# Cross-attention of a perceiver block: three key/query slots, output sums folded by TensorE and scaled on ScalarE, weight quantisation in one gap of a unit

## The chip, the cores and the metric

The kernel runs on one core of a Trainium2 chip. A core has five engines with instruction streams of their own: TensorE (PE in the profile, its weight loads PEld), VectorE (DVE), ScalarE (ACT), GpSimd (POOL) and SyncE (SP), which here only issues transfers. They wait for each other on semaphores. The metric is the device time of one launch in microseconds (us), median of three runs.

## The reference, cut to what matters

```python
# x: (16, 64, 512), ctx_1024: (16, 1601, 128), mask: (64, 1601)
def xattn(q, k, v, start_pos, mask):           # k = v = ctx, 32 heads, 8 kv heads, head size 16
    scores = einsum('bsgrd,btgd->bgrst', xq, xk) / sqrt(16)
    scores = scores + mask
    probs = softmax(scores, axis=-1)
    out = einsum('bgrst,btgd->bsgrd', probs, xv)
x = x + xattn(layernorm(x), ctx_1024, ctx_1024, 0, mask)
x = x + latent_attention(layernorm(x), ...)
x = x + ffn(layernorm(x), W0, bias0, W1, bias1)
# ffn: the two weights (and the activations) are quantised to fp8 and back,
# row by row in chunks of 128, before the products
```

The change touches the first of the three sums only, and the quantisation of the ffn weights, which is done beside it.

## The kernel before, in words

The program has a preparation, the cross-attention, the projections of the latent attention, its 64 pairs of heads, and the ffn, one behind the other. The change is in the cross-attention, `phase_cross_attention`.

That stage works in 128 units, one for each batch and kv head: unit i = 8b + g. A unit has 256 query rows (4 heads by 64 positions) in two halves of 128, and 1601 context positions in 13 tiles, the last of 65. In what follows "half 0" and "half 1" are these two.

What happens to a unit, and where:

- SyncE loads its keys into `kslot` and its queries into `qslot` (`load`, L978 to L992). Keys and queries are kept as three bf16 parts each, and the product uses six pairs of parts: 96 rows. So a load is three transfers of keys (48, 32 and 16 rows) and one of queries. There are two slots. `load` of unit i waits until VectorE has read both halves of the scores of unit i - 2.
- TensorE makes the scores of a half in one PSUM region of 1601 columns (`qk`, L1320). There is one such region: the next half's scores wait until VectorE has read this one (`max_ready`).
- VectorE adds the mask, writes the result to one of four `shift` buffers and takes the row's extreme into `negmax` (`add_max`, L1411).
- GpSimd subtracts (`move`, L1212). TensorE transposes the result tile by tile into a ring of three PSUM banks (`turn`, L1333, and `turn_last`, L1343), and ScalarE takes the exponential of each bank, four tiles at a time (`exp`, L1483), seven times for a unit.
- TensorE multiplies the probabilities by the values (`pv`, L1356). 13 tiles go to four groups of 32 partitions of `opsum`, columns 0 to 255, with a column of ones that gives the row sums. ScalarE copies that to `outT` (`take`, L1488), TensorE transposes it back into the other half of the same bank, columns 256 to 511 (`back`, L1366).
- VectorE adds the four groups (`osum`, L1419), takes the reciprocal of the row sums (L1422) and multiplies (L1425) into `outslot` (`output`). SyncE stores that.

TensorE's order in step i is: half 0 of the scores of unit i, the transposes of half 0 of unit i - 1, `pv` of unit i - 2, half 1 of the scores of unit i, the transposes of half 1 and of the last tile of unit i - 1, `back` of unit i - 2. All these orders are written out by hand; nothing is scheduled by a planner.

Two things are done beside it. GpSimd splits the keys of the next batch into their three bf16 parts, one of four steps in each of the first four units of a batch (`split`, L947 to L957), stores them to DRAM behind the fourth (`store_parts`, L962: three transfers of 400 KB), and one unit later loads the keys of the batch after that (`load_ctx`, L966: 800 KB). And VectorE quantises 28 pieces of the ffn weights in nine stages (0 to 8), a piece in four units, with one share of the work behind each of the eight `add_max` of these units; stage 8 of a piece is done behind the first `add_max` of the next piece.

Of the kernel before, what the change touches and what calls it, by code (L numbers as in the profile page):

```python
# [51 lines left out]
RING = 3  # L52
STEP_UNITS = 6
# [866 lines left out]
def phase_cross_attention(nc, x, ctx_k, ctx_v, mask, w_nat, X, ident, kparts, xattn, wdeq):  # L920
    with ExitStack() as c:
# [46 lines left out]
        kslot = [sb(f"kslot{i}", [STACK, CTX_LEN + 3], BF16) for i in range(2)]  # L968
        qslot = [sb(f"qslot{i}", [STACK, 2, P], BF16) for i in range(2)]
        vslot = [sb(f"vslot{i}", [P, NT, HD + 1]) for i in range(2)]  # L970
        slot_loaded = [sem("slot_loaded0"), sem("slot_loaded1")]
# [6 lines left out]
        def load(sp, b, g, j, first, parts_in=None):  # L978
# [4 lines left out]
            if not first:  # L983
                sp.wait_ge(max_ready, 2 * i - 2)
# [16 lines left out]
        with ExitStack() as c1:  # L1001
# [34 lines left out]
            def _(sp):  # L1036
# [11 lines left out]
                for j in range(2):  # L1048
                    load(sp, 0, j, j, True)
# [124 lines left out]
        osum = sb("osum", [P, 2, HD + 1])  # L1174
# [16 lines left out]
        osum_ready, rinv_ready = sem("osum_ready"), sem("rinv_ready")  # L1191
# [4 lines left out]
        block = c.enter_context(nc.Block())  # L1196

# [49 lines left out]
        def _(sp):  # L1247
            def store(i, s):

                sp.wait_ge(o_done, i + 1)  # L1250
# [25 lines left out]
            def step(i, b, g, j, parts_in=None, old=True):  # L1276

                load(sp, b, g, j % 2, False, parts_in)
                load_v(sp, i - 1, 1 - j % 2, False)
                if old:  # L1280
                    store(i - 4, j % 2)

            def run(b, g0, piece=None, before=None, x_tile=None):

                for j in range(4):
                    step(b * KV_HEADS + g0 + j, b, g0 + j, j, (k_stored, 48 * b + 48))
                    if j == 0 and piece is not None:
                        load_piece(piece, before)
                    if j == 2 and before is not None:
                        store_piece(before)  # L1290
                    if j == 1 and x_tile is not None:
                        load_x(x_tile)

            load_piece(0, None)
            load(sp, 0, 2, 0, False)
            step(3, 0, 3, 3, None, False)
            run(0, 4, 1, 0)
            for b in range(1, BATCH):
                for g0 in (0, 4):
                    piece = (b * KV_HEADS + g0) // 4  # L1300
                    x_tile = b // 2 - 1 if b % 2 == 0 and g0 == 4 and b > 0 else None
                    run(b, g0, piece if piece < PIECES else None, piece - 1 if piece <= PIECES else None, x_tile)
# [8 lines left out]
        def _(pe):  # L1311
# [58 lines left out]
            def step(i, k, score=True, trans=True, out=True):  # L1370

                if score:
                    qk(i, k, 0)
# [180 lines left out]
```

## Time and profile before

| | before |
|---|---|
| median of three runs | 2160.55 us (2159.18 to 2163.33) |
| the profiled execution | 2158.06 us, span of its profile 2156.5 us |
| mean granted clock of TensorE | 0.970 of full speed |
| busy share of the span | PE 89%, PEld 53%, DVE 66%, ACT 37%, POOL 33% |
| busiest groups | DVE L1411 466.4 us, ACT L1483 439.2 us, POOL L1212 448.5 us |

The busy shares are means over five stages that have different limits. The page's busiest line of TensorE is one of the latent attention (L478, 462.6 us), which the change does not touch; in the cross-attention the transposes (L1333) have 405.8 us. Only the waits inside the stage say what a change in it is worth. A row of the timeline reads: start, duration, engine, line, operation, what is written and read, count; in brackets the idle time of the engine ahead of it and what ended it. Rows of the same kind that follow one another are merged.

### The profile page before, as it was taken

To read this page: it belongs to the slowest core of one execution; us is meant where nothing else is said; L and a number is where in the kernel's file an instruction comes from. 1 tells how busy PE (TensorE), PEld (TensorE's weight loads), DVE (VectorE), ACT (ScalarE), POOL (GpSimd) and SP (SyncE) were. 2 spreads that over 40 slices of the span, in tenths; PEclk is the share of its full clock that TensorE was granted. 3 is DMA by queue.
4 is the path that set the end of the run, shared out by engine and by line. 5 is a ranking of instruction groups with operands and counts; after the bars stand their busy time and mean duration, and the time that the engine had idled before them with its cause. 6 is when DMAs were issued, how large, how long until landed. Compare 5 with 4: busy or idle time off the path is not lost. (4 is left out here: it accounts for less than half of the span.)

```text
span 2156.5 us, 45699 instructions
## 1 busy us (share of the span) xinstructions
PE 1916.5 (89%) x15936; PEld 1153.1 (53%) x15936; DVE 1434.0 (66%) x2378; ACT 796.8 (37%) x1632; POOL 707.9 (33%) x670
## 2 busy tenths in 40 slices
PE   3788888888888988888979999999999999899998
PEld 3555555555555655555644555555555555445444
DVE  7787777887777877777744555555555555449875
ACT  5444444454444544444532222222222222223111
POOL 3675556665566655566420000000000000000000
PEclk9899999999999999999989999999999999899999
DMA  3332334333333323333215100110001101020000
GB/s 128 98 115 73 111 104 118 111 93 91 108 109 109 106 82 111 108 106 100 66 35 201 30 30 30 30 30 29 27 30 30 30 30 30 8 69 6 10 10 15
DMA packets 119337, 148.75 MB, mean 69 GB/s; under 512 B 49088, under 2 KB 81472, under 8 KB 119296
## 3 DMA queue, kind: packets, MB, share of 16 engines
q1 hardware_dynamic: 113152, 115.45, 18.5%
q0 software_dynamic: 6144, 32.79, 4.5%
q8 instruction: 20, 0.33, 0.1%
q14 instruction: 21, 0.17, 0.0%
HBM read 106.50 MB, written 35.40 MB: 66 GB/s over the span
## 5 line engine op out<-in xcount | busy, mean ns | idle before, releaser
L1411 DVE CUSTOM_DVE_ANT_0 shift<-scores,maskrow 128x1601 f32<-128x1601 f32 x256 | 466.4, 1822 | 218.2 <-PE scores L1320 216.9
L1483 ACT ACTIVATE probsT<-tring 128x512 f32<-128x512 f32 (+1 forms) x896 | 439.2, 568 | 409.8 <-PE tring L1333 409.6
L1212 POOL TENSOR_SCALAR shift<-shift,negmax 128x1601 f32<-128x1601 f32 x256 | 448.5, 1753 | 408.8 <-DVE negmax L1411 408.2
L478 PE MATMUL rope_ps<-xT,wslot 128*128 128x512 f32 x1024 | 462.6, 595 | 4.5 <-DMA wslot<-in_wq_rope 4.5
L1333 PE MATMUL tring<-ident,shift 128*128 128x128 f32 x3072 | 405.8, 284 | 9.9 <-POOL shift L1212 9.8
L1333 PEld LDWEIGHTS tring<-ident,shift 128*128 128x128 f32 x3072 | 349.7, 146 | 45.6 <-issue 18.3
L1320 PE MATMUL scores<-kslot,qslot 96*128 96x512 bf16 (+1 forms) x1024 | 227.9, 347 | 156.1 <-DMA qslot<-q_stackT 132.6
L478 PEld LDWEIGHTS rope_ps<-xT,wslot 128*128 128x128 f32 x1024 | 185.9, 191 | 191.1 <-issue 190.2
L459 POOL COPY vpair<-vnat 64x32 f32 (+1 forms) x256 | 52.9, 207 | 700.0 <-PE out_ps L511 646.9
L1356 PE MATMUL opsum<-probsT,vslot 128*17 128x256 f32 (+1 forms) x3328 | 249.3, 389 | 0.7 <-ACT probsT L1483 0.7
L563 DVE COPY qb<-rope_ps 64x512 f32<-64x512 f32 x128 | 88.9, 694 | 235.7 <-PE rope_ps L478 235.7
L1320 PEld LDWEIGHTS scores<-kslot,qslot 96*128 96x128 bf16 x1024 | 81.2, 99 | 305.3 <-issue 134.4
L638 ACT ACTIVATE aprobs<-aprobs 128x512 f32<-128x512 f32 x128 | 80.6, 630 | 354.8 <-DVE aprobs L573 354.8
L1356 PEld LDWEIGHTS opsum<-probsT,vslot 128*17 128x17 f32 (+1 forms) x3328 | 103.7, 99 | 106.4 <-ACT probsT L1483 21.3
L1425 DVE TENSOR_TENSOR outslot<-osum,rinv 128x32 f32<-128x32 f32 x128 | 143.0, 1117 | 13.1
L568 DVE TENSOR_REDUCE rmax<-score_ps 128x8 f32<-128x512 f32 x128 | 88.5, 692 | 94.5 <-PE score_ps L493 94.5
L633 ACT COPY qa<-rope_ps 64x512 f32<-64x512 f32 x128 | 74.0, 578 | 161.8 <-PE rope_ps L478 161.8
L1488 ACT COPY outT<-opsum 128x256 f32<-128x256 f32 x128 | 47.6, 372 | 153.1 <-PE opsum L1356 153.1
L880 PE MATMUL up_ps<-w0T,rowT 128*128 128x512 f32 (+1 forms) x256 | 101.3, 543 | 2.7 <-ACT rowT L820 2.7
L890 PE MATMUL down_ps<-w1T,hT 128*128 128x512 f32 x224 | 97.7, 593 | 1.1 <-ACT hT L822 1.1
L573 DVE TENSOR_TENSOR aprobs<-score_ps,rmax 128x512 f32<-128x512 f32 x128 | 88.6, 692 | 4.0
L501 PE MATMUL tr_ps<-ident,aprobs 128*128 128x128 f32 x512 | 77.8, 275 | 0.0
(150 smaller groups left out, 1947.0 us busy)
## 6 DMA issues: line engine op xcount, KB each, us to landing
kparts_scratch<-kpart POOLq DMA_DIRECT2D x48, 400.2 KB, 4.1
kslot<-kparts_scratch SPq DMA_DIRECT2D x128, 150.1 KB
wslot<-in_wq_rope SPq DMA_DIRECT2D x64, 256.0 KB, 2.6
vslot<-in_ctx_v SPq DMA_DIRECT2D x128, 110.5 KB, 3.3
kfull<-in_ctx_kT POOLq DMA_DIRECT2D x16, 800.5 KB, 9.1
kslot<-kparts_scratch SPq DMA_DIRECT2D x128, 100.1 KB
wdeq_scratch<-wdone SPq DMA_DIRECT2D x28, 256.0 KB, 5.5
wslots<-wdeq_scratch SPq DMA_DIRECT2D x28, 256.0 KB, 5.8
```

The costliest lines, as they stand in the source:

```text
L478: last = nc.tensor.matmul(rope_ps[half][:], wslot[s][:, ch, :], xT[:, ch, half * 512:(half + 1) * 512], start=(ch == 0), stop=(ch == DC - 1))
L563: v.tensor_copy(q_rows[1][s][ROPE:, half * 512:(half + 1) * 512], rope_ps[half][ROPE:, :]).then_inc(rope_dve[half], 1)
L573: v.tensor_tensor(probs[h][:], score_ps[h][:], rmax[h][:].rearrange("p (a o) -> p a o", o=1).to_broadcast([P, PAIRS, SEQ]), ALU.subtract). ...
L880: last = nc.tensor.matmul(up_ps[g][:, 0:hi - lo], rowT[:, i % 2, ch, :], w0T[:, ch, lo:hi], start=(ch == 0), stop=(ch == DC - 1))
L890: last = nc.tensor.matmul(down_ps[i % 2][:], hT[:, ch, :], w1T[:, ch, :], start=(ch == 0), stop=(ch == FC - 1))
L1212: g.tensor_scalar(shift[j][:, 0:CTX_LEN], shift[j][:, 0:CTX_LEN], -1.0, negmax[:, j:j + 1], ALU.mult, ALU.add).then_inc(moved, 1)
L1320: last = nc.tensor.matmul(sc_flat[:, lo:hi], qslot[s][:, h, :], kslot[s][:, lo:hi], start=True, stop=True)
L1333: last = nc.tensor.transpose(tring[:, ring_at(k + 1, chunk), q * P:(q + 1) * P], shift[j][:, at:at + P], ident[:])
L1356: last = nc.tensor.matmul(opsum[at:at + HD + 1, 0:2 * P], vslot[s][0:rows, tile, :], probsT[s][0:rows, tile, :], start=(tile < COL_TILES), ...
L1411: v.tensor_tensor_reduce(out=shift[j][:, 0:CTX_LEN], in0=sc_flat[:, 0:CTX_LEN], in1=maskrow[:], scale=-1.0, scalar=3.0e38, op0=ALU.add, op ...
L1425: v.tensor_tensor(outslot[s][:], osum[:, :, 0:HD], rinv[:].rearrange("p (a o) -> p a o", o=1).to_broadcast([P, 2, HD]), ALU.mult).then_inc ...
L1483: a.activation(dst, src, ACT.Exp).then_inc(exped, 1)
```

## The change

1. There are three slots of keys and queries instead of two (`SLOTS`), with a semaphore each. `load` of unit i waits until both halves of unit i - 3 have been read. The preparation fills three slots instead of two. SyncE's program is written again so that in its step i it loads the keys of unit i, the values of unit i - 2, and stores the output of unit i - 5; before, that was i, i - 1 and i - 4.
2. `back` is no transpose but a product with a constant matrix `fold` (128 x 17), which adds the four groups while it turns the result: 17 columns for each half come out instead of 128. VectorE makes `fold` once, ahead of the stage, and TensorE waits for it.
3. VectorE's `output` becomes `inverse`: one reciprocal, read from PSUM. The scaling goes to ScalarE (`norm`): two ACTIVATEs with a scale from a buffer, 128 x 16 each, placed in step i between the first and the second exponential of unit i - 1, for unit i - 3. `pv` of the next unit writes to the same bank and now waits for them (`o_done`), where it waited for VectorE's sum (`osum_ready`).
4. The shares of the weight quantisation all stand in the gap between the two `add_max` of a unit: stages 8 (of the piece before) and 0; 1, 2, 3; 4; 5, 6, 7 in the four units of a piece.

```diff
-            if not first:
-                sp.wait_ge(max_ready, 2 * i - 2)
+            if not first:
+                sp.wait_ge(max_ready, 2 * (i - SLOTS) + 2)
...
-                for j in range(2):
+                for j in range(SLOTS):
                     load(sp, 0, j, j, True)
...
+            def step(i):
+
+                b, g = divmod(i, KV_HEADS)
+                load(sp, b, g, i % SLOTS, False, (k_stored, 48 * b + 48))
+                if i >= 4:
+                    load_v(sp, i - 2, i % 2, False)
+                if i >= 5:
+                    store(i - 5, (i - 5) % 2)
...
-                wait_count(pe, osum_ready, i)
+                wait_count(pe, o_done, 2 * i)
                 pe.wait_ge(exped, CHUNKS * i + CHUNKS)
...
-                    last = nc.tensor.transpose(opsum[:, at:at + OUT_ROWS], outT[k % 2][:, h * P:(h + 1) * P],
-                                               ident[0:OUT_ROWS, 0:OUT_ROWS])
+                    at = out_at(h)
+                    last = nc.tensor.matmul(opsum[:, at:at + HD + 1], outT[k % 2][:, h * P:(h + 1) * P], fold[:],
+                                            start=True, stop=True)
...
             v.memset(opsum[:], 0.0).then_inc(cleared, 1)
+            v.tensor_reduce(fold[:], ident[:].rearrange("p (t c) -> p c t", t=COL_TILES)[:, 0:HD + 1, :], AX_X,
+                            ALU.add).then_inc(fold_ready, 1)
...
-            def output(i, s):
+            def inverse(i):
                 dve.wait_ge(back_ready, i + 1)
-                wait_count(dve, o_done, i)
-
-                v.tensor_reduce(osum[:], ...).then_inc(osum_ready, 1)
-                v.reciprocal(rinv[:], osum[:, :, HD]).then_inc(rinv_ready, 1)
-                v.tensor_tensor(outslot[s][:], osum[:, :, 0:HD], ..., ALU.mult).then_inc(o_done, 1)
+                wait_count(dve, o_done, 2 * i)
+                v.reciprocal(rinv[:], opsum[:, 2 * P:4 * P].rearrange(
+                    "p (a c) -> p a c", a=2)[:, :, HD]).then_inc(rinv_ready, 1)
...
+                if score:
+                    add_max(i, k, 0)
+                if before is not None and k % 4 == 0:
+                    weights(before, (Q_STAGES - 1,))
+                if piece is not None:
+                    weights(piece, ((0,), (1, 2, 3), (4,), (5, 6, 7))[k % 4])
+                if score:
+                    add_max(i, k, 1)
                 if out:
-                    output(i - 2, k % 2)
+                    inverse(i - 2)
...
+            def norm(i, k):
+                act.wait_ge(rinv_ready, i + 1)
+                wait_count(act, stored[k % 2], 8 * (i - k % 2))
+                for h in range(2):
+                    at = out_at(h)
+                    a.activation(outslot[k % 2][:, h, :], opsum[:, at:at + HD], ACT.Copy,
+                                 scale=rinv[:, h:h + 1]).then_inc(o_done, 1)
...
                 if trans:
-                    for chunk in range(FULL_CHUNKS):
+                    exp(i - 1, k - 1, 0)
+                if done:
+                    norm(i - 3, k - 3)
+                if trans:
+                    for chunk in range(1, FULL_CHUNKS):
                         exp(i - 1, k - 1, chunk)
```

How the rows of two engines stand. VectorE first, in unit 3, the last of the first piece: the two ISA rows are `add_max`, the L139, L141 rows are stages 6 and 7, REGISTER_ALU rows are bookkeeping. Before:

```order
L1411 ISA shift,negmax<-scores,maskrow 128x1601
L1411 ISA negmax 128x1
L69 REGISTER_ALU
L139 TENSOR_TENSOR qoverw<-qhalfw,qcutw 128x512
L69 REGISTER_ALU
L1411 ISA shift,negmax<-scores,maskrow 128x1601
L1411 ISA negmax 128x1
L69 REGISTER_ALU
L141 SCALAR_TENSOR_TENSOR qvw<-qoverw,qloww 128x512
L1419 TENSOR_REDUCE osum<-opsum 128x34
L1422 RECIPROCAL rinv<-osum 128x2
L1425 TENSOR_TENSOR outslot<-osum,rinv 128x32
```

And VectorE in the same unit now, from the end of its first `add_max` (L138, L140 and L142 are stages 5 to 7):

```order
L1412 ISA negmax 128x1
L70 REGISTER_ALU
L138 TENSOR_SCALAR qcutw<-qhalfw 128x512
L70 REGISTER_ALU
L140 TENSOR_TENSOR qoverw<-qhalfw,qcutw 128x512
L70 REGISTER_ALU
L142 SCALAR_TENSOR_TENSOR qvw<-qoverw,qloww 128x512
L70 REGISTER_ALU
L1412 ISA shift,negmax<-scores,maskrow 128x1601
L1412 ISA negmax 128x1
L1419 RECIPROCAL rinv<-opsum 128x2
```

Three stages stand between the two `add_max` where one stood, and of the four operations behind the second `add_max` one is left.

ScalarE in step 7, the last ahead of its loop: 128x4x128 is the exponential of one bank. Before:

```order
L1483 ACTIVATE probsT<-tring 128x4x128 x3
L1488 COPY outT<-opsum 128x256
L1483 ACTIVATE probsT<-tring 128x4x128 x3
L1483 ACTIVATE probsT<-tring 65x256
```

And now:

```order
L1476 ACTIVATE probsT<-tring 128x4x128
L1488 ACTIVATE outslot<-opsum,rinv 128x16 x2
L1476 ACTIVATE probsT<-tring 128x4x128 x2
L1481 COPY outT<-opsum 128x256
L1476 ACTIVATE probsT<-tring 128x4x128 x3
L1476 ACTIVATE probsT<-tring 65x256
```

The two scalings stand behind the first of the seven exponentials, and the copy of the unit behind them keeps its place.

## Rows read from the trace of the kernel before

**Rows 1.** Timeline: the first scores of unit 0 and of unit 127.

```profile
51.09 1.02 PE L1320 MATMUL scores<-kslot,qslot 96*128 96x512 bf16 x4 [1.81 <-DVE opsum L1402]
1086.50 0.85 PE L1320 MATMUL scores<-kslot,qslot 96*128 96x512 bf16 x4 [0.25 <-DVE negmax L1411]
```

**Rows 2.** Timeline of unit 100 (8b + 4), 871.8 to 878.8 us.

```profile
871.86 0.85 PE L1320 MATMUL scores<-kslot,qslot 96*128 96x512 bf16 x4 [1.19 <-DMA qslot<-q_stackT]
872.54 1.51 PE L1333 MATMUL tring<-ident,shift 128*128 128x128 f32 x12
872.90 1.82 DVE L1411 CUSTOM_DVE_ANT_0 shift<-scores,maskrow 128x1601 f32<-128x1601 f32 x1
872.91 3.25 POOL L957 TENSOR_TENSOR kpart<-kfull,kpart 128x1601 bf16<-128x1601 f32 x1
873.21 1.58 ACT L1483 ACTIVATE probsT<-tring 128x512 f32<-128x512 f32 x3 [2.01 <-PE tring L1333]
873.98 1.90 PE L1356 MATMUL opsum<-probsT,vslot 128*17 128x256 f32 x26
874.64 2.06 DVE L143 TENSOR_TENSOR wdone<-qvw,qscalew 128x512 f32<-128x512 f32 x1
875.81 0.85 PE L1320 MATMUL scores<-kslot,qslot 96*128 96x512 bf16 x4
876.84 1.83 DVE L1411 CUSTOM_DVE_ANT_0 shift<-scores,maskrow 128x1601 f32<-128x1601 f32 x1
878.73 0.85 PE L1320 MATMUL scores<-kslot,qslot 96*128 96x512 bf16 x4 [0.25 <-DVE negmax L1411]
```

**Rows 3.** Waits of PE, 70 to 1080 us: total us, times, longest us.

```profile
PE scores L1320 <- DMA qslot<-q_stackT: 131.8, 74, 5.8
PE tring L1333 <- POOL shift L1212: 9.8, 14, 1.0
```

**Rows 4.** Timeline: transfers of units 100 to 102, and the first scores of unit 102.

```profile
864.07 1.93 SPq L987 DMA_DIRECT2D kslot<-kparts_scratch  x3
...
876.83 1.73 POOL L962 DMA_DIRECT2D kparts_scratch<-kpart  x3 [0.68 <-POOL kpart L957]
...
879.72 2.51 SPq L987 DMA_DIRECT2D kslot<-kparts_scratch  x3
...
881.74 0.59 POOL L966 DMA_DIRECT2D kfull<-in_ctx_kT  x1
...
882.28 0.61 SPq L991 DMA_DIRECT2D qslot<-q_stackT  x1
...
891.95 1.51 PE L1320 MATMUL scores<-kslot,qslot 96*128 96x512 bf16 x4 [5.66 <-DMA qslot<-q_stackT]
```

**Rows 5.** Windows: length, busy us by engine, granted clock, DMA share, GB/s.

```profile
878.70:885.00 6.30, 5.51 (x52) 3.41 (x53) 5.34 (x9) 2.26 (x7) 4.85 (x4) 1.00 1.01 278
885.00:891.90 6.90, 1.30 (x12) 1.00 (x10) 3.46 (x6) 1.82 (x4) 2.27 (x2) 0.96 0.62 175
891.90:901.90 10.00, 9.59 (x62) 5.99 (x62) 4.39 (x7) 3.83 (x8) 1.87 (x1) 0.69 0.10 34
```

**Rows 6.** Groups by form, of ScalarE (whole span) and VectorE (70 to 1080 us).

```profile
L642 ACT COPY aoutT<-out_ps 128x128 f32<-128x128 f32 x128 | 33.1, 259 | 4.9 <-PE out_ps L511 4.9
L1131 ACT ACTIVATE std<-var 128x8 f32<-128x8 f32 x1 | 0.2, 208 | 11.4 <-DVE var L1089 11.4
L134 DVE TENSOR_SCALAR qloww<-qvw 128x512 fp8e4<-128x512 f32 x28 | 30.6, 1094 | 0.0
L141 DVE SCALAR_TENSOR_TENSOR qvw<-qoverw,qloww 128x512 f32<-128x512 bf16 x28 | 19.2, 687 | 0.0
L125 DVE TENSOR_REDUCE qscalew<-wpiece 128x4 f32<-128x512 bf16 x27 | 18.4, 681 | 0.0
```

**Rows 7.** Timeline at the stage's end: ScalarE's copy and TensorE behind it.

```profile
1100.91 0.37 ACT L1488 COPY outT<-opsum 128x256 f32<-128x256 f32 x1 [2.07 <-PE opsum L1356]
1101.33 0.20 PEld L1366 LDWEIGHTS opsum<-ident,outT 128*128 128x128 f32 x2 [0.95 <-ACT outT L1488]
```

More of the change, by code:

```diff
@@ L1274, in load_x @@
                                      ).then_inc(xa_slot_in, 16)
[L1276 to L1292, printed above, removed]
-            load_piece(0, None)
[L1295 to L1302, printed above, removed]
+            def step(i):
[5 more added lines that the diff above has]
+                    store(i - 5, (i - 5) % 2)
+                k = i // 4
+                if i % 4 == 0 and 0 < k < PIECES:
+                    load_piece(k, k - 1)
+                if i % 4 == 3 and 0 < k <= PIECES:
+                    store_piece(k - 1)
+                if b % 2 == 0 and b > 0 and g == 6:
+                    load_x(b // 2 - 1)
+            load_piece(0, None)
+            for i in range(SLOTS, NI):
+                step(i)
             sp.wait_ge(piece_stored, 16 * PIECES)
-            load_v(sp, NI - 1, 1, False)
-            for i in range(NI - 4, NI):
+            for i in range(NI - 2, NI):
+                load_v(sp, i, i % 2, False)
+            for i in range(NI - 5, NI):
                 store(i, i % 2)
@@ L1378, in step @@
                 if score:
[L1379 removed]
+                    qk(i, k, 1, loads)
                 if trans:
@@ L1386, in _ @@
             pe.wait_ge(cleared, 1)
+            pe.wait_ge(fold_ready, 1)
             for i in range(FIRST_STEPS):
-                step(i, i, True, i >= 1, i >= 2)
-            with pe.Fori(FIRST_STEPS, NI - STEP_UNITS + 1, STEP_UNITS) as i0:
-                for k in range(STEP_UNITS):
-                    step(i0 + k, FIRST_STEPS + k)
-            step(NI, NI, False)
-            step(NI + 1, NI + 1, False, False)
+                step(i, i, 64 * (i // SLOTS) + 64, True, i >= 1, i >= 2)
+            with pe.Fori(0, (NI - FIRST_STEPS) // STEP_UNITS) as m:
+                for k in range(FIRST_STEPS, FIRST_STEPS + STEP_UNITS):
+                    step(STEP_UNITS * m + k, k, 64 * (STEP_UNITS // SLOTS) * m + 64 * (k // SLOTS) + 64)
+            step(NI, NI, 0, False)
+            step(NI + 1, NI + 1, 0, False, False)
         @block.vector
@@ L1441, in step @@
             def step(i, k, score=True, out=True, piece=None, before=None):
-                for h in range(2):
-                    share = (2 * k + h) % RUN
-                    if score:
-                        add_max(i, k, h)
-                    if piece is not None and share > 0:
-                        weights(piece, share)
-                    elif before is not None and share == 0:
-                        weights(before, RUN)
+                if score:
[6 more added lines that the diff above has]
+                    add_max(i, k, 1)
                 if out:
-                    output(i - 2, k % 2)
+                    inverse(i - 2)
             for i in range(4):
@@ L1506, in _ @@
             step(NI + 1, NI + 1, False)
+            step(NI + 2, NI + 2, False, False)
 def kernel(**inputs):
```

47 lines of the change are left out of this document (20 added, 27 removed).

## The prediction

> **What bounds the kernel now.** The stage first: unit 0 starts at 51.09 us and unit 127 at 1086.50 us [rows 1], so 127 units take 1035.4 us, 8.15 us each, nearly half of the span. Nothing outside this stretch is changed but a third load in the preparation, a small reduction ahead of unit 0 and the tail behind unit 127. Second, one ordinary unit in order of time, to see what a unit costs if nothing is late [rows 2]. Unit 100 runs from 871.86 to 878.73: 6.87 us. TensorE goes straight from the scores of half 0 (871.86) to the transposes (872.54), to the product with the values (873.98), to the scores of half 1 (875.81), 3.95 us into the unit. From there VectorE sets the end: it starts half 1 at 876.84, works 1.83 us, and the next unit's scores start at 878.73, with 0.25 us of idle put down to VectorE. So scores of half 1 to next unit is 2.92 us, and TensorE has 0.25 us to spare there.
>
> Third, what the other units have on top. TensorE waits 131.8 us, 74 times, for the load of keys and queries, up to 5.8 us [rows 3]. There are two kinds. The common one is 1.19 us, at the head of unit 100: its load was issued at 864.07 [rows 4], when unit 99 began, and landed as unit 100 should have begun; a load takes about 7.8 us, a unit 6.9. The rare one comes once in a batch. GpSimd issues 3 x 400 KB of split keys at 876.83 and 800 KB of new keys at 881.74, the load for unit 102 is issued between them (879.72 to 882.28), and unit 102 starts at 891.95, after 5.66 us of waiting [rows 4]. The transfer engines are full meanwhile (share 1.01 at 278 GB/s from 878.7 to 885.0, 0.62 behind it) [rows 5]. So that load lands 13.2 us after unit 101 began (878.73). And it costs a second time: in the unit behind the wait the granted clock is 0.69, a mix of 2.4 and 1.2 GHz, and it takes 10.0 us instead of 6.9 [rows 5]; before it TensorE had been idle for 5.66 us, and in the ordinary stretch ahead the clock is 1.00.
>
> So the stage is bound by a chain through TensorE and VectorE at 6.88 us, plus late loads; 127 x 6.88 = 873.8 us of 1035.4, and 161.6 us are lateness, low clock and small disturbances.
>
> **Third slot.** A load is now issued when the unit three back has been read: a unit earlier, two units ahead of its use. The ordinary load has 13.8 us for its 7.8: that wait is gone. The batch's storm: the load for unit 102 is issued at the start of unit 100, 5 us ahead of GpSimd's first transfer, and is nearly landed by then. The one that meets the storm is now unit 103's, issued at the start of unit 101 as unit 102's was. It needs 13.2 us and has units 101 and 102, two times at least 7.2 us, 14.4: it just fits. SyncE's order keeps the rest in place: values are still asked for behind the product of four units back, and the store of a unit one step later, which has a unit of margin against its buffer's reuse. With the wait the idle of 5.66 us goes and, I take it, the low clock. What is late next is the chain itself. Removed: everything over 6.88 us in a unit, 161.6 us, if nothing new comes.
>
> **Scaling on ScalarE.** This is the new cost. The product with the values now waits until ScalarE has scaled the previous result, and that stands behind the first exponential. In [rows 2] the first exponential starts at 873.21, 1.35 us into the unit; three take 1.58 us, so the next instruction can start some 0.5 us later, 1.85 to 1.95. Then two small ACTIVATEs. The trace has none of 16 columns; the nearest are 208 ns for 8 columns and 259 ns for 128 [rows 6]. Overlapped, the pair ends at about 2.17; one behind the other at the dearer price, with a wait ahead, at 2.5. ScalarE's copy ends at 1101.28 and TensorE's load starts at 1101.33 [rows 7], so 0.05 us of handing over, and up to 0.15 if TensorE must then work through its last wait. The product starts at 2.12 us today. So it is moved back by 0.1 to 0.55 us; I take 0.3, pair of 0.21 each plus 0.15. Queued behind the waiting product are the scores of half 1, and behind them VectorE, which sets the end: the delay goes into each unit in full. What VectorE loses (the sum and the multiplication) stood ahead of its first half, which is read at 872.90 + 1.82, 2.86 us into the unit, and needed at 3.95 [rows 2]. It was not on this chain, so it is worth nothing.
>
> The Trainium skill, page "ScalarE: Activation LUTs", section "What ACT_TABLE_LOAD costs", says that an ACTIVATE takes 186 ns plus 0.83 ns a column, that each operand read from a buffer adds 93 ns, and that neighbours overlap by 93 ns. By that the pair would be 0.49 us as an estimate instead of 0.42, the delay 0.37 and the time 9 us higher; no row here has a scale from a buffer, so the trace neither confirms nor denies it.
>
> **The fold.** As a true fp32 product it is issued in two passes, as the product with the values is (26 instructions for 13 tiles) [rows 2], so there are four weight loads where there were two of 0.20 us together [rows 7]: 0.2 us more, less what 17 instead of 128 columns save. TensorE has 0.25 us to spare there. Between 0 and 0.2 us a unit reach the end; I take 0.05. The reduction that makes it stands ahead of unit 0: 0.1 to 0.3 us once.
>
> **Quantisation in one gap.** The gap was 872.90 + 1.82 = 874.72 to 876.84, 2.1 us, and grows by the 0.35 us above to about 2.4. Stages 5 to 7 are three operations of which the dearest, L141, takes 0.69 us [rows 6]: at most 2.1 us. Stages 1 to 3 have one of that size and two on four columns. The first of stage 4, L134, takes 1.09 us in the mean [rows 6] and stands where it stood. Stages 8 and 0 are what may not fit: L143 takes 2.06 us in unit 100, since it waits for GpSimd's 3.25 us operation that started at 872.91 [rows 2], and stage 0 adds 0.68 [rows 6]: 2.8 us against 2.4, 0.35 us late, in 14 units: 5 us. In the other 14 firsts of a piece GpSimd has no split, and I take it to fit.
>
> **GpSimd.** Once in a batch TensorE waits for it, 0.7 us (9.8 us in 14) [rows 3], since it issues three transfers ahead of a subtraction. With longer units around it about 0.2 is left, beyond the chain: 3 us.
>
> **Sum.** 127 x (6.88 + 0.30 + 0.05) = 918.2, plus 5 and 3, less 0.7 for the first two units, which have no product with the values, plus 0.2 for fold: 925.7 us for the 1035.4, so 109.7 us less. The profiled execution took 2158.06: 2048.4. The median of the runs is 2.5 us above it: about 2051 us.
>
> **Rivals.**
> (a) The storm's wait moves to unit 103 instead of going. For it: the margin is 14.4 less 13.2, 1.2 us, and the stage offers the same bytes in less time. Against: behind 885 the transfer engines are only 0.62 busy and later 0.10 [rows 5], and the load behind the storm is issued at the same distance as before. Landing 3 us later than today means 2 us of wait in 15 batches, 30 us: 2081. Chance 0.10.
> (b) The scaling costs nearly nothing, because ScalarE's small instructions overlap: 0.1 us a unit for all of it. 127 x 0.25 = 32 us less: 2019. For it the 208 ns row; against, that the pair must still follow the exponential. Chance 0.09.
> (c) Slower: the granted clock. Each unit gets a second short idle in TensorE, some 0.45 us ahead of the product beside the one ahead of the scores. If that kept the clock down, unit by unit: 3.1 us for a clock of 0.69 is 1 us per 0.1 of clock, so the 110 us are used up when the stage's mean clock is below 0.91, and at 0.88 it is 127 x 1.2 = 152 us more: 2203. Against: unit 100 had idle of 1.19 us [rows 2] and the clock behind it was 1.00 until the long wait [rows 5]. Chance 0.04. The Trainium skill, page "TensorE: Matmul & The Clock Gate", section "A second HAM failure mode: psum-queue depth-cycling", describes this: short idles between groups of matmuls that make the clock swing. The window from 878.7 us on, clock 1.00, does not show it.
>
> **Chances and range.** The forecast has 0.76. Its own bounds are those of the scaling and the fold: 0.1 to 0.6 us a unit instead of 0.35, so 2019 to 2083; most of it lies in 2030 to 2075. With (a) and (b) the range that leaves out no more than 2 in 10 is 2026 to 2086. A measurement of this kernel tells 0.2%, 4 us, from no change. Faster is the forecast, (a) and (b): 0.95; slower (c) and what I have not thought of: 0.04; within 0.2% lies between them: 0.01.
>
> **What the profile after would show.** Right: in the waits TensorE's line for the queries' load nearly gone; units of 7.1 to 7.4 us; the product with the values starting 2.3 to 2.7 us into a unit, its idle ended by ScalarE; the stage's mean clock near 1.00; one unit in eight some 0.3 us longer, with VectorE's half 1 behind L126. Wrong: a wait for the queries' load in the last unit of each batch (a); a start at 2.2 (b); the clock below 1.00 in units without a long wait (c); or VectorE late in units other than the first of a piece, which would say that the gap is too small for the shares.

## The result: 2086.7 us for 2161.7, 3.5% faster, and 36 us slower than forecast

| | before | changed |
|---|---|---|
| median of four runs | 2161.74 us | 2086.69 us (2083.95 to 2087.71) |
| ratio of the two | | 0.9652, 95% interval 0.9635 to 0.9669 |
| the profiled execution | 2158.06 us, span 2156.5 | 2087.64 us, span 2085.9 |
| unit 0 to unit 127 | 1035.4 us | 960.6 us |
| the rest of the span | 1121.1 us | 1125.3 us |

The forecast was 2051 us with a range of 2026 to 2086. The direction was right and so was the source of the gain, the third slot. The size was not: 110 us were forecast and 75 came. One step of the prediction, the quantisation in one gap, carries most of the error.

From the page of the changed kernel: the span, the busy times and the granted clock in 40 slices.

```profile
span 2085.9 us, 46153 instructions
PE 1915.7 (92%) x16192; PEld 1175.2 (56%) x16192; DVE 1370.0 (66%) x2123; ACT 835.9 (40%) x1888; POOL 687.3 (33%) x670
PEclk9999999999999999999899999999999999899999
```

TensorE was busy for 1916 us and still is; what went is its idle time. Which idle time, the waits of PE say (55 to 1010 us, same columns as [rows 3]).

```profile
PE scores L1318 <- DVE negmax L1412: 43.0, 64, 2.1
PE opsum L1354 <- ACT outslot L1488: 38.3, 119, 0.4
PE tring L1331 <- POOL shift L1217: 4.0, 13, 0.6
```

The 131.8 us of waiting for the queries' load [rows 3] are gone without a rest. Two new lines stand in their place: 38 us for the scaling on ScalarE, 0.3 us a unit, which was forecast, and 43 us for VectorE, which was not. (The 2.1 us stand at unit 1, in `slots_only` and `late_store` below as well; behind it the wait is 1.1 us at most.)

The batch's storm of transfers is still there, and TensorE no longer sees it. Windows over unit 96, unit 101 (where the transfer engines are full) and unit 102, to be read against [rows 5]:

```profile
780.10:787.30 7.20, 6.76 (x64) 4.66 (x64) 4.95 (x6) 3.82 (x10) 3.50 (x2) 1.00 0.24 68
818.10:825.80 7.70, 6.99 (x65) 4.70 (x66) 6.08 (x8) 3.85 (x10) 4.69 (x4) 1.00 1.02 270
825.80:833.00 7.20, 6.80 (x64) 4.69 (x64) 4.52 (x8) 4.04 (x11) 3.48 (x2) 1.00 0.48 149
```

Where [rows 5] have a window with 1.30 us of TensorE's work in 6.9 us and then a clock of 0.69, there are ordinary units at clock 1.00.

A unit's length, start of its first scores to the next unit's in the timeline, repeats from batch to batch. The table has the mean of 13 batches (units 8 to 111) for the eight units of a batch.

| unit of a batch | 0 | 1 | 2 | 3 | 4 | 5 | 6 | 7 |
|---|---|---|---|---|---|---|---|---|
| before, us | 6.93 | 7.74 | 7.04 | 7.78 | 6.91 | 12.82 | 9.22 | 7.66 |
| changed, us | 7.25 | 7.27 | 7.36 | 8.11 | 8.01 | 7.69 | 7.26 | 7.85 |

The forecast was 7.23 everywhere, 7.58 in unit 4 and 7.43 in unit 5. Units 3 and 7, the last of a piece of weights, are 0.85 and 0.6 us longer than the ordinary 7.26, and nothing was forecast for them. Unit 4 is 0.75 longer, where 0.35 were forecast. The timeline of unit 99 (8b + 3) and of the start of unit 100 shows why; from 810.04 on the rows belong to unit 100:

```profile
801.93 0.85 PE L1318 MATMUL scores<-kslot,qslot 96*128 96x512 bf16 x4 [0.24 <-DVE negmax L1412]
802.96 1.83 DVE L1412 CUSTOM_DVE_ANT_0 shift<-scores,maskrow 128x1601 f32<-128x1601 f32 x1 [1.00 <-PE scores L1318]
803.29 0.60 ACT L1476 ACTIVATE probsT<-tring 128x512 f32<-128x512 f32 x1 [1.20 <-PE tring L1331]
803.62 1.52 POOL L955 CAST kpart<-kfull 128x1601 bf16<-128x1601 f32 x1
803.78 0.43 ACT L1488 ACTIVATE outslot<-opsum,rinv 128x16 f32<-128x16 f32 x2
804.45 1.90 PE L1354 MATMUL opsum<-probsT,vslot 128*17 128x256 f32 x26 [0.33 <-ACT outslot L1488]
804.71 0.71 DVE L138 TENSOR_SCALAR qcutw<-qhalfw 128x512 bf16<-128x512 fp8e4 x1
805.11 1.77 POOL L1217 TENSOR_SCALAR shift<-shift,negmax 128x1601 f32<-128x1601 f32 x1
805.54 1.88 DVE L140 TENSOR_TENSOR qoverw<-qhalfw,qcutw 128x512 bf16<-128x512 fp8e4 x1
806.28 0.85 PE L1318 MATMUL scores<-kslot,qslot 96*128 96x512 bf16 x4
807.55 0.69 DVE L142 SCALAR_TENSOR_TENSOR qvw<-qoverw,qloww 128x512 f32<-128x512 bf16 x1
808.16 1.82 DVE L1412 CUSTOM_DVE_ANT_0 shift<-scores,maskrow 128x1601 f32<-128x1601 f32 x1
810.04 0.85 PE L1318 MATMUL scores<-kslot,qslot 96*128 96x512 bf16 x4 [0.96 <-DVE negmax L1412]
...
811.75 3.24 POOL L958 TENSOR_TENSOR kpart<-kfull,kpart 128x1601 bf16<-128x1601 f32 x1
...
812.82 2.72 DVE L144 TENSOR_TENSOR wdone<-qvw,qscalew 128x512 f32<-128x512 f32 x1
```

Two costs can be read here. ScalarE's scalings run from 803.78 to 804.21, and the product with the values starts at 804.45, 2.52 us into the unit instead of 2.12. And L140, stage 6, which took 0.68 us in every unit of the kernel before (L139 there), takes 1.88: it starts while GpSimd's subtraction runs (805.11 to 806.88) and ends 0.54 us behind it. The three stages take from 804.71 to 808.16, 3.45 us. Half 0 was begun 1.03 us behind the start of its scores; at that distance half 1 would have been begun at 807.31, and it is begun at 808.16. The row at 810.04 shows what comes of it: the next unit's first scores wait 0.96 us for VectorE. In unit 100 it is L144, stage 8, that takes 2.72 us beside GpSimd's long split (2.06 before, [rows 2]). Stage 6 as a group, before (L139) and now (L140), same columns as [rows 6]:

```profile
L139 DVE TENSOR_TENSOR qoverw<-qhalfw,qcutw 128x512 bf16<-128x512 fp8e4 x28 | 19.1, 680 | 0.0
L140 DVE TENSOR_TENSOR qoverw<-qhalfw,qcutw 128x512 bf16<-128x512 fp8e4 x28 | 51.8, 1849 | 3.6
```

### The profile page after: what moved, and what is told of

The parts are those of the page before. It is cut to its first block and busy times, and to the rows that moved or that the text cites. A ratio compares the mean times of both kernels' runs of the same rounds, so it can differ in the third digit from the quotient of the medians.

```text
span 2085.9 us, 46153 instructions
## 1 busy us (share of the span) xinstructions
PE 1915.7 (92%) x16192; PEld 1175.2 (56%) x16192; DVE 1370.0 (66%) x2123; ACT 835.9 (40%) x1888; POOL 687.3 (33%) x670
## 5 line engine op out<-in xcount | busy, mean ns | idle before, releaser
L1476 ACT ACTIVATE probsT<-tring 128x512 f32<-128x512 f32 (+1 forms) x896 | 450.7, 571 | 298.4 <-PE tring L1331 298.3
L1217 POOL TENSOR_SCALAR shift<-shift,negmax 128x1601 f32<-128x1601 f32 x256 | 428.6, 1676 | 355.3 <-DVE negmax L1412 353.6
L1331 PE MATMUL tring<-ident,shift 128*128 128x128 f32 x3072 | 387.8, 276 | 4.0 <-POOL shift L1217 4.0
L1331 PEld LDWEIGHTS tring<-ident,shift 128*128 128x128 f32 x3072 | 333.2, 141 | 37.1 <-issue 9.1
L1354 PE MATMUL opsum<-probsT,vslot 128*17 128x256 f32 (+1 forms) x3328 | 243.0, 381 | 40.6 <-ACT outslot L1488 39.5
L1318 PE MATMUL scores<-kslot,qslot 96*128 96x512 bf16 (+1 forms) x1024 | 219.8, 337 | 54.4 <-DVE negmax L1412 45.2
L512 PEld LDWEIGHTS out_ps<-aprobsT,vpair 128*18 128x18 f32 x1024 | 17.4, 96 | 102.5 <-issue 79.7
```

The costliest lines, as they stand in the source:

```text
L1217: g.tensor_scalar(shift[j][:, 0:CTX_LEN], shift[j][:, 0:CTX_LEN], -1.0, negmax[:, j:j + 1], ALU.mult, ALU.add).then_inc(moved, 1)
L1318: last = nc.tensor.matmul(sc_flat[:, lo:hi], qslot[s][:, h, :], kslot[s][:, lo:hi], start=True, stop=True)
L1331: last = nc.tensor.transpose(tring[:, ring_at(k + 1, chunk), q * P:(q + 1) * P], shift[j][:, at:at + P], ident[:])
L1354: last = nc.tensor.matmul(opsum[at:at + HD + 1, 0:2 * P], vslot[s][0:rows, tile, :], probsT[s][0:rows, tile, :], start=(tile < COL_TILES), ...
L1476: a.activation(dst, src, ACT.Exp).then_inc(exped, 1)
```

## The experiments

Each ran in four executions beside seven of the kernel before on the same chip (the first row of the table: four beside four). The medians of the kernel before differ from chip to chip (2162 to 2169 us), so kernels are compared by their ratio to it.

| kernel | median us | ratio to before, 95% interval | unit 0 to 127, us |
|---|---|---|---|
| changed | 2086.69 | 0.9652 (0.9635 to 0.9669) | 960.6 |
| `changed_again` | 2087.90 | 0.9629 (0.9613 to 0.9645) | 961.2 |
| `two_slots` | 2196.50 | 1.0129 (1.0103 to 1.0155) | 1067.4 |
| `slots_only` | 2042.71 | 0.9414 (0.9386 to 0.9441) | 916.1 |
| `spread` | 2083.30 | 0.9605 (0.9578 to 0.9633) | 956.8 |
| `norm_first` | 2074.51 | 0.9563 (0.9535 to 0.9591) | 947.9 |
| `spread_norm_first` | 2041.65 | 0.9415 (0.9389 to 0.9442) | 915.9 |
| `half_move` | 2049.91 | 0.9451 (0.9427 to 0.9474) | 922.8 |
| `late_store` | 2020.73 | 0.9312 (0.9288 to 0.9335) | 894.6 |
| `gaps_by_engine` | 2008.75 | 0.9255 (0.9231 to 0.9278) | 883.1 |
| `gaps_second` | 2025.29 | 0.9344 (0.9328 to 0.9361) | 900.4 |

And the units of a batch, as above:

| kernel | 0 | 1 | 2 | 3 | 4 | 5 | 6 | 7 |
|---|---|---|---|---|---|---|---|---|
| `two_slots` | 7.48 | 7.58 | 7.49 | 8.04 | 7.96 | 12.38 | 9.24 | 8.01 |
| `slots_only` | 6.87 | 6.87 | 7.64 | 6.87 | 7.58 | 8.38 | 6.87 | 6.87 |
| `spread` | 7.25 | 7.27 | 7.64 | 7.27 | 7.58 | 9.08 | 7.25 | 7.27 |
| `norm_first` | 6.87 | 7.13 | 7.36 | 8.11 | 8.02 | 8.06 | 6.87 | 7.85 |
| `spread_norm_first` | 6.87 | 6.87 | 7.64 | 6.87 | 7.58 | 8.38 | 6.87 | 6.87 |
| `half_move` | 7.25 | 7.27 | 7.26 | 7.26 | 7.34 | 7.27 | 7.25 | 7.26 |
| `late_store` | 6.87 | 6.87 | 7.64 | 6.87 | 7.58 | 6.87 | 6.87 | 6.87 |
| `gaps_by_engine` | 6.95 | 6.87 | 6.87 | 6.87 | 7.42 | 6.87 | 6.88 | 6.87 |
| `gaps_second` | 6.87 | 6.87 | 7.82 | 6.87 | 6.87 | 6.87 | 7.89 | 6.87 |

### The third slot taken away: `two_slots`

```diff
-SLOTS = 3
+SLOTS = 2
```

> The changed kernel with SLOTS = 2, nothing else: loads wait for the unit two back again. Theory A: all of the gain is the third slot; with two, the batch's load that meets GpSimd's 2 MB waits again (a unit of some 13 us instead of 7.7, then one at half clock, 2.3 us more, 15 batches, 117 us) and ordinary units wait some 0.3 us for theirs (90 units, 27 us): ratio to the kernel before 1.02 to 1.04 where the changed kernel has 0.965, so slower than before. Rival B: VectorE's relief does much of it, ratio under 1.00.

Measured: 1.0129. Slower than before, as theory A has it, by less than it said (1.02 to 1.04). Waits of PE, 60 to 1100 us:

```profile
PE scores L1318 <- DMA qslot<-q_stackT: 100.6, 64, 5.2
PE opsum L1354 <- ACT outslot L1488: 33.6, 104, 0.4
```

The wait for the queries is back with three quarters of its size (131.8 us before), and units 5 and 6 are at 12.4 and 9.2 us again, with the clock below 1.00 in the second. The other units wait little: at 7.3 us or more a unit is nearly as long as a load. So within the changed kernel the third slot is worth 1.0129 less 0.964, 5% or 105 us, and all else in the change together costs 1.3%, some 28 us, if the slots stay two. Rival B is out.

### The third slot alone: `slots_only`

```diff
-                wait_count(pe, o_done, 2 * i)
+                wait_count(pe, osum_ready, i)
...
-                    last = nc.tensor.matmul(opsum[:, at:at + HD + 1], outT[k % 2][:, h * P:(h + 1) * P], fold[:],
-                                            start=True, stop=True)
+                    last = nc.tensor.transpose(opsum[:, at:at + OUT_ROWS], outT[k % 2][:, h * P:(h + 1) * P],
+                                               ident[0:OUT_ROWS, 0:OUT_ROWS])
...
-                    inverse(i - 2)
+                    output(i - 2, k % 2)
```

> The changed kernel with its output path undone (transpose back, sum, reciprocal and multiplication on VectorE, product with the values waiting for the sum) and the quantisation in both gaps: so the kernel before plus the third slot and SyncE's new order alone. The reduction for the fold matrix is still made and not used. Theory A: the third slot removes all waits for loads and the low clock behind them, units of 6.9 us: 2012 to 2022 us, so the rest of the change costs some 70 us. Rival: the third slot alone leaves a wait in the last unit of each batch, 2040 or more.

Measured: 0.9414, 2042.7 us. The kernel before with the slots and SyncE's new order, and nothing else but an unused reduction, beats the changed kernel by 0.0215 to 0.0238 of the time before, 47 to 52 us. That is less than the 70 us expected. The time lies where the rival had it (2040 or more), but not for its reason: no wait for a load is left. Waits of PE, 60 to 960 us:

```profile
PE scores L1320 <- DVE negmax L1414: 52.9, 124, 1.0
PE tring L1333 <- POOL shift L1219: 14.1, 15, 1.0
```

The first line is 0.25 us in most units, which lies in the 6.87 us; five units of a batch are at exactly that. But unit 2 takes 7.64, unit 4 7.58 and unit 5 8.38. They did not show before, as the waits for loads gave GpSimd the time: in unit 58 (a unit 2) its long split starts 1.99 us into the unit, and 0.98 us into it in the kernel before; in unit 60 it is 1.99 and 0.87 us.

### Scaling ahead of the first exponential: `norm_first`

```diff
-                if trans:
-                    exp(i - 1, k - 1, 0)
                 if done:
                     norm(i - 3, k - 3)
                 if trans:
-                    for chunk in range(1, FULL_CHUNKS):
+                    for chunk in range(FULL_CHUNKS):
                         exp(i - 1, k - 1, chunk)
```

> The changed kernel with the two scalings ahead of the first exponential of a step instead of behind it. The reciprocal is ready as the unit starts and the first exponential only 1.36 us later, so they should fit into ScalarE's idle time. Theory A: the base of 7.26 us a unit is the scaling on the chain; the product with the values starts at 2.12 us again, units that VectorE's gap or GpSimd do not hold up take 6.88 us; 0.38 us in some 85 of 127 units, 32 us less: 2050 to 2060. Rival B: the scaling waits for the reciprocal and pushes the exponentials: product still at 2.4 or later, time 2080 or more. Rival C: TensorE's larger fold is the chain, units stay above 7.1.

Measured: 0.9563, 14 to 19 us less than the changed kernel, where 32 were expected. Units 0 and 6 are at 6.87 as theory A has it, and the next rows, of the start of unit 44, show the scalings in ScalarE's idle time, between the reciprocal and the first exponential:

```profile
381.54 0.85 PE L1318 MATMUL scores<-kslot,qslot 96*128 96x512 bf16 x4 [1.35 <-DVE negmax L1412]
381.69 0.44 ACT L1488 ACTIVATE outslot<-opsum,rinv 128x16 f32<-128x16 f32 x2 [1.11 <-DVE rinv L1419]
382.90 0.60 ACT L1476 ACTIVATE probsT<-tring 128x512 f32<-128x512 f32 x1 [0.77 <-PE tring L1331]
```

Rival B is out (nothing is pushed), and so is C: with the fold in place, units take 6.87 us, so the fold costs nothing. Unit 1 is at 7.13: stage 3, third in its gap, is late there too. The gain is small since units 2, 3, 4 and 7 moved by no more than 0.01 us: VectorE sets their end. The shorter unit also makes unit 5 longer in six of 13 batches (8.96 to 8.97 us instead of 7.33 to 7.35), each of them with a fall of the granted clock.

### Quantisation back in both gaps: `spread`, and both edits: `spread_norm_first`

Stages 8 | 0, 1 2 | 3, 4 | 5, 6 | 7 are also how the kernel before has them.

```diff
-                    weights(piece, ((0,), (1, 2, 3), (4,), (5, 6, 7))[k % 4])
+                    weights(piece, ((), (1, 2), (4,), (6,))[k % 4])
                 if score:
                     add_max(i, k, 1)
+                if piece is not None:
+                    weights(piece, ((0,), (3,), (5,), (7,))[k % 4])
```

> The changed kernel with the quantisation stages back in both gaps of a unit: 8 | 0, then 1, 2 | 3, then 4 | 5, then 6 | 7 (left: between the two add_max, right: behind the second). Theory A: what made the prediction 35 us too fast is that a VectorE operation with two sources that starts second or third in a gap finds GpSimd's subtraction running and waits for its end (1.85 us instead of 0.68), which makes half 1 late by 0.85, 0.6 and 0.75 us in three units of a batch. With at most one such operation first in each gap: L140's successor back at 0.68 to 0.7 us, these units at 7.26 to 7.45, about 28 us less than the changed kernel, 2055 to 2062 us. Rival B: the second gap is short (1.1 us), so what is moved there makes the next unit's half 0 late, and time stays at 2080 to 2090.

Measured: 0.9605, 5 to 10 us less than the changed kernel; the two intervals overlap, and it is the units that tell what moved. The part of theory A that it was made for holds: units 3 and 7 are at 7.27. But the sum is a miss: unit 4 went only from 8.01 to 7.58, unit 2 went up from 7.36 to 7.64 and unit 5 from 7.69 to 9.08. Waits of PE, 60 to 1000 us:

```profile
PE tring L1331 <- POOL shift L1217: 13.6, 15, 1.0
```

The timeline of this kernel at unit 45 (a unit 5):

```profile
389.01 0.85 PE L1318 MATMUL scores<-kslot,qslot 96*128 96x512 bf16 x4 [0.46 <-DVE negmax L1412]
389.10 3.19 POOL L1217 TENSOR_SCALAR shift<-shift,negmax 128x1601 f32<-128x1601 f32 x2
390.85 2.07 PE L1331 MATMUL tring<-ident,shift 128*128 128x128 f32 x12 [0.99 <-POOL shift L1217]
391.78 2.74 DVE L129 TENSOR_SCALAR qscalew<-qscalew 128x4 f32<-128x4 f32 x1
392.24 0.59 POOL L967 DMA_DIRECT2D kfull<-in_ctx_kT  x1
...
392.88 1.61 POOL L1217 TENSOR_SCALAR shift<-shift,negmax 128x1601 f32<-128x1601 f32 x1
```

And the window over the same unit, same columns as [rows 5]:

```profile
389.00:398.70 9.70, 8.58 (x65) 5.40 (x66) 7.20 (x9) 3.95 (x10) 5.41 (x5) 0.82 0.81 247
```

GpSimd comes late out of its second long split and the three issues behind it, TensorE's transposes wait 1 us for it, and the granted clock of that unit is 0.82. VectorE's lateness had hidden this: what one engine gives back, the next one takes. L129, an operation of four columns, waits through the end of one subtraction, the issue of a load and the whole next subtraction, and ends 0.03 us behind that.

Unit 2 shows the same exchange at the other end. Stage 3 now stands first behind the second `add_max` of unit 1 and takes its own 0.69 us, but the subtraction beside it takes 1.89 us instead of 1.62. So in unit 50 GpSimd's long split starts 2.00 us into the unit instead of 1.70, and the stage that meets it (L135) takes 2.73 us instead of 2.46. The operation that comes first costs VectorE nothing and GpSimd 0.3 us. And theory A's condition was too narrow: it speaks of operations with two sources, but L129 and L135 have one and wait as well.

> Both edits together. If both costs are as theory A has them, most units take 6.9 us, the unit with GpSimd's long split some 0.5 us more and the one behind it, where GpSimd is late, 0.5 us more: 127 x 6.9 + 15 = 891 us of stage instead of 961, so 2012 to 2022 us. If the two are one cost seen twice, no better than the better of the two alone, 2050.

Measured: 0.9415, 2041.7 us, better than `norm_first` alone by 0.0148 of the time before (32 us) and than `spread` alone by 0.0190 (41 us). So the two are not one cost. It misses the 2012 to 2022 by the same units 2, 4 and 5, which are those of `slots_only` to 0.01 us. That pair of kernels settles two terms: with the scaling out of the way, the new output path takes as long as the old one (915.9 and 916.1 us from unit 0 to unit 127). VectorE's relief brings nothing, and the fold costs nothing.

### What makes L140 long: `half_move`

```diff
-                g.tensor_scalar(shift[j][:, 0:CTX_LEN], shift[j][:, 0:CTX_LEN], -1.0, negmax[:, j:j + 1],
+                g.tensor_scalar(shift[j][:, 0:801], shift[j][:, 0:801], -1.0, negmax[:, j:j + 1],
```

> The changed kernel with GpSimd's subtraction on 801 of 1601 columns (the other columns go unsubtracted into the exponential). Only GpSimd's time changes, from 1.6 to about 0.8 us, 256 times. Theory A: L140 (second in its gap, 1.85 us) waits for GpSimd's running subtraction, so it falls to 1.0 to 1.2 us; half 1 is late by 0.1 or less in the last unit of a piece instead of 0.6 to 0.85, the unit behind the fourth split is not late: 20 to 34 us less than the changed kernel, ratio to the kernel before 0.949 to 0.956. Rival B: the operation is slow by itself or for the PSUM traffic around it: L140 stays at 1.8 and the ratio at 0.963 or more.

Measured: 0.9451, 39 to 44 us less than the changed kernel, more than the 20 to 34 expected. Groups by form of this kernel, 60 to 1000 us, same columns as [rows 6]:

```profile
L1217 POOL TENSOR_SCALAR shift<-shift,negmax 128x801 f32<-128x801 f32 x255 | 253.4, 995 | 482.5 <-DVE negmax L1412 481.8
L140 DVE TENSOR_TENSOR qoverw<-qhalfw,qcutw 128x512 bf16<-128x512 fp8e4 x28 | 33.7, 1205 | 3.6
```

And its timeline at unit 51 (a unit 3):

```profile
425.72 0.95 POOL L1217 TENSOR_SCALAR shift<-shift,negmax 128x801 f32<-128x801 f32 x1 [0.51 <-DVE negmax L1412]
425.99 1.21 DVE L140 TENSOR_TENSOR qoverw<-qhalfw,qcutw 128x512 bf16<-128x512 fp8e4 x1
```

VectorE's operation was not touched, it waits for no semaphore of GpSimd's, and it went from a mean of 1849 ns in the changed kernel to 1205. It ends 0.53 us behind GpSimd's subtraction, as in the changed kernel (0.54), and that is shorter by 0.8 us here. All late units of the batch are gone but 0.1 us in unit 4. So L140 waits for GpSimd, and rival B is out.

The Trainium skill, page "SBUF — State Buffer", section "SBUF: two separate sides", has this as a rule: VectorE and GpSimd share one pair of ports as an exclusive lock, which a VectorE operation with two SBUF inputs or in a two-port mode needs; whichever starts first keeps it for its whole instruction and the other is blocked. For VectorE the trace agrees, with 1.88 us where the operation has 0.68 of its own; the TENSOR_SCALAR of four columns that takes 2.74 us fits if it runs in a two-port mode, which no trace here shows. For GpSimd it agrees in part: a subtraction that met a VectorE operation with 0.41 us of its 0.69 left took 1.89 us instead of 1.62, so 0.27 more and not 0.41.

### GpSimd's issues later: `late_store`

```diff
-                    if parts and u == 3:
+                    if parts and u == 4:
                         store_parts(pool, b + 1)
```

> spread_norm_first, and GpSimd issues its three stores of split keys behind the next unit's subtractions instead of ahead of them. In spread_norm_first the sixth unit of a batch (8b + 5) takes 8.05 us, some 9.6, because its transposes wait 1 us for GpSimd, which had split for 3.2 us, waited 0.7 and issued for 1.7. Theory A: without the issue ahead that unit is back at 6.9 to 7.0 and the low clock in it gone: 127 x 6.9 + 15 x 1.5 = 899 us of stage for 916, ratio 0.933 to 0.936 (spread_norm_first has 0.9415). Rival B: the later store makes the next batch's loads late, and the wait comes back as one for the queries' load.

Measured: 0.9312, 2020.7 us, a little better than expected. Unit 5 is at 6.87 in all batches, and PE's waits (60 to 960 us) have no line for GpSimd any more, and none for a load; beside one wait of 0.8 us for ScalarE there is:

```profile
PE scores L1318 <- DVE negmax L1412: 25.9, 36, 0.9
```

The low clock went with the wait: `spread_norm_first` had three falls behind the stage's first units, this one has none. Rival B is out, no load came late.

### Stages laid out by what GpSimd runs beside them: `gaps_by_engine` and `gaps_second`

```diff
-                if before is not None and k % 4 == 0:
-                    weights(before, (Q_STAGES - 1,))
...
-                    weights(piece, ((), (1, 2), (4,), (6,))[k % 4])
+                    weights(piece, ((0, 1, 2), (4,), (), (7,))[k % 4])
                 if score:
                     add_max(i, k, 1)
                 if piece is not None:
-                    weights(piece, ((0,), (3,), (5,), (7,))[k % 4])
+                    weights(piece, ((3,), (5,), (6,), (8,))[k % 4])
```

> late_store, with the stages of a piece laid out by what GpSimd runs beside them: 0 1 2 | 3, then 4 | 5, then nothing | 6, then 7 | 8 (left of the bar between the two add_max, right behind the second): no operation with two sources second in a gap, and none in the gap of the units in which GpSimd has its 3.2 us operations (8b + 2 and 8b + 4). Theory A: these two units, 7.64 and 7.58 us in spread_norm_first, take 6.9: 22 us less than late_store, stage 880 us, ratio 0.922 to 0.927, 2000 to 2010 us. Rival B: what stands behind the second add_max now makes half 0 or the reciprocal late, and the gain is under 10 us.

Measured: 0.9255, 2008.8 us. Ratio and time lie in the expected range, but the gain over `late_store` is 12 us and not 22 (that kernel had come out 4 us or more below its own expectation). Unit 2 went from 7.64 to 6.87, unit 4 only from 7.58 to 7.42, for one reason, seen in the timeline of unit 52:

```profile
416.72 3.25 POOL L958 TENSOR_TENSOR kpart<-kfull,kpart 128x1601 bf16<-128x1601 f32 x1
417.50 0.68 DVE L126 TENSOR_REDUCE qscalew<-wpiece 128x4 f32<-128x512 bf16 x1
418.21 1.78 DVE L129 TENSOR_SCALAR qscalew<-qscalew 128x4 f32<-128x4 f32 x1
420.26 1.83 DVE L1412 CUSTOM_DVE_ANT_0 shift<-scores,maskrow 128x1601 f32<-128x1601 f32 x1
```

A reduction of 512 columns beside GpSimd's operation takes its usual 0.68 us; a TENSOR_SCALAR of four columns takes 1.78 and ends with GpSimd's. The last kernel tried to move it:

```diff
-                    weights(piece, ((0, 1, 2), (4,), (), (7,))[k % 4])
+                    weights(piece, ((0,), (3,), (), (7,))[k % 4])
...
-                    weights(piece, ((3,), (5,), (6,), (8,))[k % 4])
+                    weights(piece, ((1, 2), (4, 5), (6,), (8,))[k % 4])
```

> gaps_by_engine with stage 0 alone in the gap of the unit that has GpSimd's second long split (8b + 4): 0 | 1 2, then 3 | 4 5, then nothing | 6, then 7 | 8. In gaps_by_engine that unit takes 7.42 us since L129, four columns, waits 1.78 us for GpSimd. Theory A: it is at 6.9, 0.5 us in 14 units and 0.2 in 7: 8 us less than gaps_by_engine, ratio to the kernel before 0.921 to 0.924. Rival B: stages 4 and 5 behind the second add_max wait for GpSimd's subtraction, make half 0 late, and the gain is lost: ratio 0.925 or more.

Measured: 0.9344, 2025.3 us, worse by 0.9%. Theory A's unit 4 is at 6.87, and rival B came true beside it, in units 2 and 6, which stand behind the gap with stages 4 and 5. Timeline:

```profile
406.57 1.88 POOL L1217 TENSOR_SCALAR shift<-shift,negmax 128x1601 f32<-128x1601 f32 x1 [1.78 <-DVE negmax L1412]
407.19 1.54 DVE L138 TENSOR_SCALAR qcutw<-qhalfw 128x512 bf16<-128x512 fp8e4 x1
408.73 1.80 DVE L1412 CUSTOM_DVE_ANT_0 shift<-scores,maskrow 128x1601 f32<-128x1601 f32 x1
```

Stage 5, third operation of its gap, waits for GpSimd (0.42 us of its own, L138 elsewhere), and half 0 is begun 2.29 us into the unit instead of 1.03. So what stands behind the second `add_max` can come onto the chain after all.

> The changed kernel as it is, so that it stands on one chip with the versions below and beside the kernel before. Both theories: ratio 0.963 to 0.967 as measured, VectorE's three late units of a batch at 8.11, 8.01 and 7.8 to 7.9 us.

Measured: 0.9629 for the changed kernel on another chip, and 0.6 us more from unit 0 to unit 127; the three late units are at 8.11, 8.01 and 7.85 us, as expected. `gaps_by_engine`, at 0.9255, is below it by 0.0374 of the time before, some 80 us. It is the fastest of the versions tried.

## Why the prediction was wrong, step by step

- **What bounds the kernel, third slot**: right. The waits for loads went, the storm's load fits (unit 103 starts without waiting for it), and the low clock behind the wait went too. The slot alone is worth 126 us on its chip.
- **Scaling on ScalarE**: the cost on the chain was right, its two terms were not: forecast 0.30 us a unit and 0.05 for the fold, measured 0.39 and nothing (units 0, 1 and 6 at 7.26 against 6.87 in `spread_norm_first`). The pair takes 0.43 us, as 2 x 0.21 said, and starts 1.85 us into the unit; the handing over to TensorE takes 0.24 us and not 0.05 to 0.15. The fold's term, forecast and not found, made up for half of that by luck: what is left is 7.26 for 7.23, 127 x 0.03 = 4 us of the error. By the rule of the Trainium skill, page "ScalarE: Activation LUTs", section "What ACT_TABLE_LOAD costs", the pair would be 0.49 as an estimate; the trace has 0.43, and 0.27 us for each ACTIVATE.
- **Quantisation in one gap**: this is the step that failed. It said "at most 2.1 us" for stages 5 to 7 and costed only stages 8 and 0, 5 us in all. Stages 5 to 7 took 3.45 us in unit 99. Measured over 14 batches against 7.26: unit 3 0.85 us, unit 7 0.6, unit 2 0.1, unit 4 0.75: 2.3 us a batch, 32 us. What failed is the reading of a duration. The 0.69 us of L141 were read where it stood first behind `add_max`: there it starts ahead of GpSimd's subtraction, and GpSimd loses the time. Second or third in a gap, an operation starts behind and waits to the end. `half_move` shows that it is GpSimd. The rows had shown it: L143 at 2.06 us was put down to the one long operation of GpSimd, and L134's mean of 1.09 us was taken as its own duration, where it is 0.42 in unit 6 and 1.77 in unit 2. The prediction's own last sign of being wrong came, VectorE late in other units than the first of a piece. It read that sign as a gap too small for the shares, and that is not what happened: alone, the three stages of that gap take 1.79 us (0.42, 0.68 and 0.69).
- **GpSimd**: TensorE's wait for it was seen, but under-sized: 0.2 us forecast for unit 5, 0.46 measured in most batches: 4 us.
- **Outside the stage**: nothing forecast, 4.2 us more measured. Some 2.4 of them come as the latent attention ends and the ffn begins. Windows of 30 us there, in the kernel before and in the changed one, from the same place in the program:

```profile
1866.00:1896.00 30.00, 23.21 (x143) 13.17 (x138) 10.36 (x24) 5.45 (x11) 0.00 (x0) 0.77 0.00 1
```

```profile
1791.90:1821.90 30.00, 23.82 (x145) 14.23 (x144) 8.98 (x22) 5.05 (x11) 0.00 (x0) 0.67 0.00 1
```

The clock stayed low longer there (0.67 for 0.77), in code that is the same. Why was not tried. It is no fixed price of the change: the rest of the span is 1121.2 us in `gaps_second`, as before, and 1123.6 to 1126.2 in the other versions. Together: 4 + 27 + 4 + 4 = 39 us, the difference of the profiled execution (2087.6) from its sum (2048.4). The median is off by 36 only because the 2.5 us added for it did not come: it lies 1 us below the profiled execution.
- **Range**: it had bounds for the scaling and the fold, none for the gaps. So it ended 0.7 us short.
- **Rivals**: none of the three came. In `spread`, `norm_first`, `slots_only` and `spread_norm_first` the clock fell in some units, but behind waits for VectorE and GpSimd that (c) had not named, and never in most units. What (b) wanted, scaling at no cost, came in `norm_first` by another place in ScalarE's order, not by overlap.

## What to carry to other kernels

A duration holds for the place where it was read. Before short operations are moved behind one another, see for each row what the neighbouring engine ran at that moment, and price it at both; a mean between two clear values (0.42 and 1.8 us) is a wait, not a duration. Where a long wait goes, list every engine's work in that stretch: the time it had given them is gone, and the next one in line (here VectorE, then GpSimd) has to be looked at in the same edit. And a new consumer of a result is put where its engine is idle, ahead of the work that the chain waits for: that was worth 41 us here once the gaps were spread, and 14 to 19 before.

## What the runs showed of the hardware

- A VectorE TENSOR_SCALAR of four columns took 0.16 to 0.17 us by itself, and 0.45, 1.18 to 1.41, 1.78 and 2.74 to 2.77 us where GpSimd was at work; each of these long ones ended 0.02 to 0.03 us behind an operation of GpSimd. A TENSOR_REDUCE of 512 columns (0.67 to 0.69 us) and the mask addition from PSUM (1.81 to 1.83 us) were the same beside GpSimd and without it.
- Such a wait is no idle time in the profile: it stands inside the VectorE row's duration, as in L140's 1.88 us.
- The granted clock can fall behind much shorter idle than the 5.66 us of the kernel before. Unit 45 of `spread`, with waits of 0.46 and 0.99 us, had 0.82 and took 9.7 us; unit 53, with 0.43 and 1.00 us, took 8.44 us without a fall. Seven of 13 batches were of the first kind. The changed kernel, whose waits ahead of and in that unit are 0.9 us for VectorE and up to 0.6 us for GpSimd, has no fall behind the stage's first units. What decides between the batches was not found.
- An ACTIVATE of 128 x 16 from PSUM with its scale in a buffer takes 0.27 us, two in a row 0.43.
